# A Mamba-style layer on eight cores: y formed as channels by tokens from B^T C, without states

## The edit

The hidden tiles are turned as before, but all four chunks are scaled by their factors in one operation and nothing is split. For each group B^T C is formed for all four chunks (`cross`); the three ahead stay as `cbT`, the own one is masked. y of a tile comes out as channels by tokens (`form_y`): three matmuls of the scaled inputs with `cbT`, and one with the decay matrix for each of the tile's two heads. The gate is formed in the same orientation, tile by tile with its weights as stationary operand; C is projected without a split from own tokens. The decays' differences move from VectorE (128 operations) to GpSimd (except in group 0), the clamp at zero becomes an absolute value on ScalarE; the skip term goes to GpSimd, tile by tile. The sum of squares is made by a reduction on VectorE and a matmul with ones. The core of the diff:

```diff
-            def turn_b(g):
+            def cross(g):
+                o = turn_bank(g * TURNS)
                 pe.wait_ge(silu, g * NT + 2)
-                for c in range(PRE):
-                    nc.tensor.transpose(o[:, c * P:(c + 1) * P], bT[:, c * P:(c + 1) * P], id_sb[:, :])
-                nc.tensor.matmul(o[:, OWN:], bT[:, OWN:], cT[:, g % 2, :], start=True, stop=True
-                                 ).then_inc(turn, 1)
+                for c in range(NC):
+                    ins = nc.tensor.matmul(o[:, c * P:(c + 1) * P], bT[:, c * P:(c + 1) * P], cT[:, :],
+                                           start=True, stop=True)
+                ins.then_inc(turn, 1)
...
-            def gate_half(g, h):
...
-                for k in range(KD):
-                    ins = nc.tensor.matmul(o[:, :], hTo[:, k, :], wg[:, g % 2, k, hs(h)],
-                                           start=(k == 0), stop=(k == KD - 1))
+            def gate_tile(k):
...
+                for kd in range(KD):
+                    ins = nc.tensor.matmul(gbank[:, q * P:(q + 1) * P], wgt[:, k % NGW, kd, :],
+                                           hTo[:, kd, HIST:], start=(kd == 0), stop=(kd == KD - 1))
+                ins.then_inc(gt, 1)
...
-            def to_state(g, h):
-            def across(g, h):
-            def within(g, h):
-            def turn_y(g, h, part=0):
...
+            def form_y(k):
+                g, j = divmod(k, CT)
+                a, q = divmod(k, CT // 2)
+                pe.wait_ge(hev, k + 1)
+                pe.wait_ge(mm, a + 1)
+                pe.wait_ge(cbe, g + 1)
+                if q == 0:
+                    need(pe, p1, a)
+                    need(pe, p2, a)
+                cols = slice(q * P, (q + 1) * P)
+                src = hin[:, k % NIN, :]
+                for c in range(PRE):
+                    nc.tensor.matmul(past[:, cols], src[:, c * P:(c + 1) * P], cbT[:, c * P:(c + 1) * P],
+                                     start=(c == 0), stop=(c == PRE - 1))
+                for i in range(2):
+                    lo = (2 * j + i) * P
+                    ins = nc.tensor.matmul(own[i * HD:(i + 1) * HD, cols],
+                                           src[:, OWN + i * HD:OWN + (i + 1) * HD],
+                                           dec[:, g % 2, lo:lo + P], start=True, stop=True)
+                ins.then_inc(yd, 1)
...
+                if n > 0 and n % NT == 1:
...
+                    for k in range(KD):
+                        ins = nc.tensor.matmul(bank[m % 2][:, 0:HIST + P], wcc[:, g % 2, k, :], hTo[:, k, :],
+                                               start=(k == 0), stop=(k == KD - 1))
...
+            def sum_squares(g, where):
+                pe.wait_ge(red, 2 * (g + 1))
+                pe.wait_ge(s_onec, 1)
+                for h in range(2):
+                    ins = nc.tensor.matmul(where[:, 0:1], sqs[:, h, :], onec[:, :], start=(h == 0), stop=(h == 1))
+                ins.then_inc(nrm, 1)
...
+            def magnitude(g, h):
...
+                nc.scalar.activation(heads(g, h), heads(g, h), ACT.Abs).then_inc(dab, 1)
...
-            def hidden_lo(g, t):
-            def log_decay(g, h):
...
+            def take_hidden(k):
...
+                V.tensor_tensor(hin[:, k % NIN, :].rearrange("p (c h n) -> p c h n", c=NC, h=2),
+                                bank[2 + i % 2][:, :].rearrange("p (c h n) -> p c h n", c=NC, h=2),
+                                tmq[:, 0:NC, 2 * k:2 * k + 2].unsqueeze(3).to_broadcast([P, NC, 2, HD]),
+                                ALU.mult).then_inc(hev, 1)
+            def take_own(a):
...
+                V.tensor_tensor(zz[:, :], own[:, :], tiles4(dT, a).rearrange("p j n -> p (j n)"), ALU.add
+                                ).then_inc(p1, 1)
+            def take_past(a):
...
+                V.tensor_tensor(yv[:, half(a)], past[:, :], tiles4(ecsb, a).rearrange("p j n -> p (j n)"),
+                                ALU.mult).then_inc(p2, 1)
+            def add_parts(a):
...
+                V.tensor_tensor(yv[:, half(a)], yv[:, half(a)], zz[:, :], ALU.add).then_inc(p3, 1)
+            def reduce_squares(a):
...
+                V.tensor_reduce(sqs[:, a % 2, :], sq[:, half(a)].rearrange("p (j t) -> p t j", j=CT // 2),
+                                mybir.AxisListType.X, ALU.add).then_inc(red, 1)
...
-            def own_inputs(g, h):
-            def add_parts(g, h):
...
+            def skip_part(k):
+                n = tile_of(k)
+                pool.wait_ge(silu, n + 1)
+                need(pool, p1, 2 * (k // CT - 1) + k % CT // (CT // 2) + 1)
+                G.tensor_scalar(dT[:, k % CT, :], conv[:, n % NCV, OWN:], tab(k // CT, CD + k % CT), None,
+                                ALU.mult).then_inc(skp, 1)
+            def difference(g, i):
+                h, lo = i // 2, i * HPG // 4
+                pool.wait_ge(ld_dec[h], 16 * (g + 1))
+                o = by_tile(dec[:, g % 2, lo * P:(lo + HPG // 4) * P])
+                lo += g * HPG
+                G.tensor_tensor(o, o, tmq[:, F_CS, lo:lo + HPG // 4].unsqueeze(2)
+                                .to_broadcast([P, HPG // 4, P]), ALU.subtract).then_inc(dm, 1)
...
                 for t in range(NT):
+                    n = g * NT + t
+                    if n > 1:
+                        project(n)
...
+                    if hidden_of(n - 2) is not None:
+                        turn_hidden(hidden_of(n - 2))
+                    if t == 3:
+                        cross(g)
+                    if g > 0 and t in (2, 4, 6, 8):
+                        project_out((g - 1) * NPAIR + (t - 2) // 2)
+                    for k in outputs_at(n):
+                        form_y(k)
+                    if t > 1:
+                        gate_tile(g * CT + t - 2)
```

More of the change, by code:

```diff
@@ L51 @@
 HIST = TAPS
-NRAW, NW = 4, 3
+NRAW, NW = 4, 4
+NGW = 4
 NCV = 4
@@ L72, with hidden_of, tile_of, split_of @@
 ).convert(kind=np.polynomial.Polynomial, domain=[-1, 1], window=[-1, 1]).coef.tolist()
-def build(nc, x, live, lora_gate, norm_w, w_tiles, w_gate, conv_tab, dt_bias, a_log, d_skip, w_out,
-          ffn_w, ffn_b, lora_a, lora_b, lora_as, lora_bs, ident, causal, rank_sel, cs_scr, out):
+def hidden_of(n):
+    g, t = divmod(n, NT)
+    return g * CT + t - 2 if 0 <= n < NTILES and t > 1 else None
+def tile_of(k):
+    return k // CT * NT + 2 + k % CT
+def split_of(n):
+    g, t = divmod(n, NT)
+    return 1 + g * NS + (t - 1 if t > 1 else 0)
+def done_projection(i):
+    return 1 if i == 0 else (i - 1) // NS * NT + (i - 1) % NS + 2 + ((i - 1) % NS > 0)
+def turn_of(k):
+    return k // CT * TURNS + 1 + k % CT
+def outputs_at(n):
+    first = {NT - 3: [0], NT - 2: [1, 2], NT - 1: [3], NT: [4, 5], NT + 1: [6], NT + 2: [7]}
+    if n <= NT + 2:
+        return first.get(n, [])
+    k = hidden_of(n - Y_LAG)
+    return [] if k is None else [k]
+def build(nc, x, live, lora_gate, norm_w, w_tiles, w_c, w_gate, conv_tab, dt_bias, a_log, w_out,
+          ffn_w, ffn_b, lora_a, lora_b, lora_as, lora_bs, ident, causal, rank_sel, cs_scr, ecs_scr, out):
     with ExitStack() as ctx:
@@ L84, in build @@
         bank = [ctx.enter_context(nc.psum_tensor(f"bank{i}", [P, 512], F32)) for i in range(8)]
+        past, own, gbank = bank[4], bank[5], bank[6]
         id_sb = sb("id_sb", [P, P])
@@ L141, in build @@
[L141 to L151, removed]
+        hin = sb("hin", [P, NIN, NC * P])
@@ new lines, in build @@
+        dT = sb("dT", [P, CT, P])
+        ecsb = sb("ecsb", [P, CT, P])
+        zz = sb("zz", [P, HALF])
+        gy = sb("gy", [P, 2 * GC])
+        sg, yv = gy[:, 0:GC], gy[:, GC:]
+        sq = sb("sq", [P, GC])
+        sqs = sb("sqs", [P, 2, P])
+        dec = sb("dec", [P, 2, HPG * P])
+        px = gy[:, :].rearrange("p (c d) -> p c d", c=NC)
+        hflat = hin[:, :, :].rearrange("p i n -> p (i n)")
+        xn = hflat.rearrange("p (c d) -> p c d", c=NC)
+        pe_, pp, prelu, pdt = (gy[:, i * SEQ:(i + 1) * SEQ] for i in range(4))
@@ L152, in build @@
         cuts = np.cumsum([0] + 2 * [SEQ] + 2 * [OWN] + [P]).tolist()
-        pa, pcs, pdec, pdtd, pecs = (hin[:, i:j] for i, j in zip(cuts[:-1], cuts[1:]))
+        pa, pcs, pdec, pdtd, pecs = (hflat[:, i:j] for i, j in zip(cuts[:-1], cuts[1:]))
         ones = cbm[:, :]
[L155 to L158, removed]
+        lsel = zz[:, :].rearrange("p (k n) -> p k n", k=KD)
@@ L159, in build @@
+        ra, rb = sq[0:2 * RANK, 0:D], sq[0:2 * RANK, D:2 * D]
+        la = dec[:, 1, :].rearrange("p (k i) -> p k i", k=KD)
+        lb = rawo[:, :, :].rearrange("p a n -> p (a n)").rearrange("p (k o) -> p k o", k=KD)
         products = yv.rearrange("p (i o) -> p i o", i=2)
         x1T = conv[:, 0, :].rearrange("p (k t) -> p k t", k=KD)
-        biasb = hc[:, 0:D]
-        s_const, s_id, s_nw, s_dtb, s_mix = (sem(n) for n in "s_const s_id s_nw s_dtb s_mix".split())
+        biasb = zz[:, :]
@@ L166, in build @@
```

(208 more changed lines are left out.)

699 lines of the change are left out of this document (219 added, 480 removed).

## The computation

```python
h = x * rsqrt(mean(x*x) + EPS) * norm_w
gate, hBC, dt = split(h @ in_proj_w.T)                 # 8192, 8192 + 2*1024, 128
hid, B, C = split(silu(causal_conv(hBC, conv_w, conv_b)))
dt = softplus(dt + dt_bias);  A_full = -exp(A_log) * dt
hc = hid * dt                                          # per head
A_cs = cumsum(A_full, axis=tokens_of_chunk)
M = einsum('ihn,jhn->ijh', C, B) * exp(segsum(A_full)) # lower triangle
Y_diag = einsum('ijh,jhp->ihp', M, hc)
states = einsum('lhn,hl,lhp->hpn', B, decay_to_end, hc)# of the chunks before
Y_off  = einsum('lhn,hpn,hl->lhp', C, prev_states, exp(A_cs))
y = Y_diag + Y_off + Dp * hid
yg = y * silu(gate)
y = yg * rsqrt(mean_of_group(yg*yg) + EPS) * gnorm_w
x = layernorm(2*x + y @ out_proj_w.T)
x = layernorm(x + x @ (kernel + lora terms) + bias)
```

## Baseline

| | before |
|---|---|
| time, median of 3 runs (range) | 527.21 us (527.09 to 529.05) |
| span of the profiled execution, slowest core | 526.5 us |
| TensorE matmuls busy | 472.0 us (90%), 2,142 records |
| TensorE weight loads busy | 356.8 us (68%) |
| VectorE busy | 439.9 us (84%) |
| ScalarE busy | 297.5 us (57%) |
| GpSimd busy | 276.2 us (52%) |
| DMA | 69.00 MB, mean 131 GB/s |
| chain that ended last | TensorE 57%, VectorE 33% |
| low parts of the hidden inputs on VectorE (`hdl`) | 52.0 us |
| granted TensorE clock, this core | 0.952 of full |

### Its profile

One profiled execution on the slowest core, in us unless ns is written; L12 is line 12 of the kernel. 1 busy time (PEld: TensorE's weight loads), 2 busy tenths in 40 slices (PEclk: granted clock), 3 DMA queues, 4 the chain that ended last, 5 costly groups with the idle time before them and its releaser, 6 DMA issues.

```text
span 526.5 us, 6860 instructions; the slowest of 8 cores (506.5 to 526.5 us)
## 1 busy us (share of the span) xinstructions
PE 472.0 (90%) x2142; PEld 356.8 (68%) x2142; DVE 439.9 (84%) x758; ACT 297.5 (57%) x533; POOL 276.2 (52%) x215
## 2 busy tenths in 40 slices
PE   2879989997999889997999799997999799996965
PEld 1647568775886678775886588675877588755741
DVE  2596699879996999699996999699997999998852
ACT  3534567564855585465764495566646485737410
POOL 5502444553754566445655386445646385636540
PEclk9998989998999989998999999998999899999686
DMA  8947244434335414533344413633453432311200
GB/s 206 296 168 254 70 136 141 172 110 158 102 112 201 151 60 137 219 120 119 122 151 151 159 46 114 221 120 120 141 179 102 160 90 80 112 63 59 80 20 21
DMA packets 24596, 69.00 MB, mean 131 GB/s; under 512 B 3216, under 2 KB 3744, under 8 KB 23152
## 3 DMA queue, kind: packets, MB, share of 16 engines
q1 hardware_dynamic: 24144, 67.95, 38.3%
q10 hardware_dynamic: 288, 0.52, 0.4%
q0 software_dynamic: 128, 0.09, 0.2%
HBM read 68.22 MB, written 0.33 MB: 130 GB/s over the span
## 4 chain that ended last, share of the span: by engine, by line
PE 57%; DVE 33%; issue 4%; ACT 2%; DMA 2%; SPq 0%; POOLq 0%; DVEq 0%; POOL 0%; ACTq 0%
PE bank L321 13%; PE bank L323 13%; PE bank L322 13%; DVE dec L854 12%; DVE conv L809 9%; PE bank L381 5%; PE bank L412 5%; PE bank L366 3%; PE bank L401 2%; DMA rawc<-w_tiles 2%; DVE hin L825 2%; DVE hdl L836 2%; DVE sg L959 2%; DVE ygl L895 2%; PE bank L572 1%
## 5 line engine op out<-in xcount | busy, mean ns | idle before, releaser
L809 DVE SCALAR_TENSOR_TENSOR conv<-bank,ctab,conv 128x511 f32<-128x511 f32 (+3 forms) x240 | 169.5, 706 | 44.2 <-ACT conv L608 37.7
L1084 POOL TENSOR_TENSOR wcl<-rawc,wch 128x512 fp32r<-128x512 f32 x81 | 110.4, 1366 | 163.5 <-ACT wch L584 163.0
L321 PE MATMUL bank<-hTh,wch 128*128 128x512 f32 (+1 forms) x324 | 140.7, 434 | 28.4 <-DVE conv L809 26.7
L323 PE MATMUL bank<-hTh,wcl 128*128 128x512 f32 (+1 forms) x324 | 127.8, 394 | 0.0
L322 PE MATMUL bank<-hTl,wch 128*128 128x512 f32 (+1 forms) x324 | 127.4, 393 | 0.0
L608 ACT ACTIVATE conv<-bank,ctab 128x512 f32<-128x512 f32 x80 | 59.6, 744 | 77.0 <-PE bank L323 76.9
L321 PEld LDWEIGHTS bank<-hTh,wch 128*128 128x128 f32 x324 | 64.3, 198 | 49.9 <-issue 35.6
L1090 POOL TENSOR_TENSOR wol<-rawo,woh 128x1024 fp32r<-128x1024 f32 x30 | 72.4, 2412 | 23.2 <-ACT woh L594 21.7
L322 PEld LDWEIGHTS bank<-hTl,wch 128*128 128x128 f32 x324 | 64.8, 200 | 16.0 <-issue 5.0
L323 PEld LDWEIGHTS bank<-hTh,wcl 128*128 128x128 f32 x324 | 63.9, 197 | 13.6
L854 DVE TENSOR_SCALAR dec<-dec,tmq 128x128 f32<-128x128 f32 x128 | 67.5, 598 | 0.0
(11 more groups left out here) (139 smaller groups left out, 679.0 us busy)
## 6 DMA issues: line engine op xcount, KB each, us to landing
rawc<-w_tiles SPq DMA_DIRECT2D x81, 256.0 KB, 3.0
wg<-w_gate SPq DMA_DIRECT2D x32, 512.0 KB, 4.5
rawo<-w_out SPq DMA_DIRECT2D x32, 512.0 KB, 3.5
dec<-cs_scr SPq DMA_DIRECT2D x8, 1024.0 KB, 6.9
dec<-lora_a SPq DMA_DIRECT2D x1, 1024.0 KB, 11.8
ysv<-lora_b SPq DMA_DIRECT2D x1, 1024.0 KB, 13.5
weff<-ffn_w SPq DMA_DIRECT2D x1, 1024.0 KB, 16.2
sg<-x ACTq DMA_DIRECT2D x2, 256.0 KB, 6.6
```

The costliest lines, as they stand in the source:

```text
L321: nc.tensor.matmul(out_, wh, xh, start=first, stop=False)
L323: return nc.tensor.matmul(out_, wl, xh, start=False, stop=last)
L809: V.scalar_tensor_tensor(out=o, in0=i, scalar=tab(g, w + TAPS - 1 - s), in1=o, op0=ALU.mult, op1=ALU.add).then_inc(done, 1)
L1084: G.tensor_tensor(wcl[:, m % NW].rearrange("p k n -> p (k n)"), rawc[:, m % NRAW, :], wch[:, m % NW].rearrange("p k n -> p (k n)").bitcast ...
```

## Expected

The prediction took TensorE to set the pace, its other time being mostly waits for the convolution. From 527 us it took 6 (TensorE's work), 20 (waiting for VectorE) and 6 (last chain): 495 us, range 468 to 529.

## Timing with the edit

Faster: a run takes 0.61% less time than it did.

The changed kernel takes 524.84 us (median of 5 runs, 524.4 to 525.33) against 527.21 us: 0.9939 of the time before, 95% interval 0.9917 to 0.996. It is faster by 0.6%, not by the 6% that was forecast. In single runs of some kernels one die shows a lower granted clock than the other and the time is some 7% longer; such runs are left out.

The account below looks back on a forecast made before the run.

Parts of the forecast that it names:

- TensorE's work falls by 0.7 us a group: TensorE, each of eight groups: 19 us of work goes, 18.4 us comes; 6 us less in all.
- The price of a new record: TensorE, each group: about 160 unsplit float32 records of 128 columns at 0.115 us each, 18.4 us.
- the pieces that go: TensorE, each group: gate 6.9 us, heads' own part 3.4, state sums 4.1, state's use 1.7, C 1.7, turns 1.3: 19.
- the 6.9 us that were forecast: TensorE, each group: the old gate in eight matmuls, 16 records at about 0.43 us, goes.
- Of the 26.7 us of waiting for VectorE, 20 are won: TensorE's wait before projections' first matmuls: VectorE, freed of 67.5 us of decays' differences, seldom holds it; 20 us won.
- The last chain is shorter by 6 us: End of the kernel, TensorE busy 25.38 of 37 us: without state and turn of y, perhaps 6 us less.
- The way to a slower kernel: TensorE's small matmuls: weight loads don't hide, a 128-column record takes 0.148 us, adding 42 us, ending at 537; slower 0.15.
- nearly the time before: Whole kernel: the outcome of the same time as before, given a chance of 0.05 beside faster 0.80 and slower 0.15.

## Looking back

### Why the prediction was wrong

**The main cause.** The time hardly moved because the change gave back, on TensorE, what it won by freeing VectorE. In the kernel before, VectorE formed the decays' differences in two lots of eight operations a group, and the second lot (4.98 us) stood ahead of the convolution that the next projection needs. TensorE waited 3.6 us there and then lost 1.5 us at half clock: 5.1 of 58.1 us. The change removes that. But TensorE's work at full clock rose from 53.0 to 54.4 us a group, new waits took 2.5 us, and a group ended at 56.9 us; the first group grew from 50.0 to 64.4 us. When only those differences and their clamp were moved off VectorE, and the old form with state, splits and turns was kept, the kernel took 498.8 us against 524.8 with the whole change and 527.2 before. So this relief of VectorE is worth 28 us, and the rest of the change costs 26 beside it: between the two profiles 19.6 us in the six middle groups and 13.2 in the first one, less 6.0 at the start and the end. Of these 26 us, moving two of VectorE's operations up in its order won back 11.3, and fetching one load earlier 5.8; the two were not run together, and no run isolates the rest.

**TensorE's work falls by 0.7 us a group: wrong in sign, by small terms.** The price of a new record was right: 0.115 us was forecast for an unsplit float32 record of 128 columns, and the 160 new records take 18.3 us a group, 0.115 us each; in the gate's rows they start 0.112 us apart. The Trainium skill ("TensorE: Matmul & The Clock Gate", section "LDWEIGHTS (loading the stationary operand)") gives a load's time in ns as its columns divided by 1.2, which makes an estimate of 107 ns for 128 columns. The trace agrees: records of 64 moving columns started 0.108 us apart in the kernel before, those of 128 columns 0.112 in the changed one, both with 128 columns of stationary operand.

The balance was wrong: it counted only what goes and what comes, without the sum of squares (0.4 us a group), and took what stays as unchanged. By the distances between starts, on the slowest core of each kernel, the pieces that go sum to 18.1 us a group, not 19, and those that come to 18.7. The turns of the hidden tiles, which stay, take 3.6 us for 3.1, and the nine projections 26.2 for 25.9 at full clock. How the 1.4 us divide among these stays open, since the border between two operations can be drawn in two ways. In the kernel before, the eight records of half a gate begin at 159.21 us and start 0.43 us apart; the projection behind them reads:

```profile
162.24 0.79 PE L321 MATMUL bank<-hTh,wch 128*128 128x512 f32 x1
162.87 0.39 PE L322 MATMUL bank<-hTl,wch 128*128 128x512 f32 x1
```

The gate's last record starts 0.03 us ahead of the projection's first, whose successor then comes 0.63 us later, where behind a turn it is 0.31. With 0.43 us for each of its 16 records the gate took the 6.9 us that were forecast; by the next start it took 6.1, and the projections the rest. Leaving out half of the gate's records took 22 us off the changed kernel, which shows that these records are on the path.

**Of the 26.7 us of waiting for VectorE, 20 are won: the wait went, the win did not stay.** The wait ahead of projections fell from 28.4 to 2.7 us. But all idle time of TensorE from the first B^T C to the end only fell from 33.8 to 32.8 us, so 1 us was won, not 20 (in the six middle groups 6.5: 21.5 became 15.0). In the place of the old wait TensorE waits, in each group, 0.84 us for decays times B^T C, 1.21 us for the adding of a group's output, which frees the output's bank, and 0.42 us for scaled inputs. All of these end on VectorE, which works through its list in order and has the needed operation late in it. With the operations behind the first two waits moved up in VectorE's order the kernel took 513.6 us: 11.3 us of the lost gain lay in the order of two operations.

**The last chain is shorter by 6 us: near in size, but moved.** From the start of the last group's B^T C to the end it takes 77.2 us for 85.6, although the output projection now waits 6.6 us there for GpSimd to form the low part of its weights (what this wait is worth was not tested). In exchange y and gate are formed already in the first group, which the forecast didn't count: 50.0 us became 64.4. About 7 of these 14.4 are work that used to come a group later (a core without the wait for the load took 56.7 us). The rest is one late load: the gate's weights, now needed tile by tile from the start, landed 9.76 us after their issue behind other transfers, TensorE waited 1.9 us, and its clock stood at half for 10 us. With that one load ahead of the others the kernel took 519.1 us.

**The half clock was not in the sum.** The window before the change showed a clock of 0.97 where 1.00 is possible, 1.8 us in 60, and the forecast didn't use it. It is the price of the long wait: matmuls 0.43 us apart behind it, 0.23 otherwise, and a clock of 1.00 in the same stretch once the differences alone had left VectorE. The Trainium skill (the same page, section "HAM oscillation — how this bites in real kernels") describes a kernel in which every wait for data is followed by work at the low clock; here the wait of 3.6 us in each group agrees, and after waits of 0.4 to 1.2 us in the changed kernel's steady groups the clock stayed at 1.00. A wait need not last 3.6 us for this: on core 5 of the changed kernel the first group's only wait of that stretch, 1.7 us for decays times B^T C, was followed by half clock too.

**The way to a slower kernel did not come.** It was that weight loads don't hide and a record of 128 columns takes 0.148 us, which would end at 537 us; the records took 0.115 us. What came, nearly the time before, had been given a chance of 0.05.

### What to carry to other kernels

Where one engine is busy nine tenths of the time and a second one holds it up once in each round, look at what stands ahead of the late operation in the second engine's list: moving that alone to a third engine was worth 28 us here, more than the rebuilt algorithm. When matmuls are cut into smaller ones, add up both sides by the distance between starts, borders included, and what the change does to the matmuls that stay: 19 against 18.4 us is no gain to bank on. A stage that moves from the last round to the first isn't saved, and here it needed its data while earlier transfers kept the DMA engines fully busy.

### What was not expected of the hardware

An operation of VectorE with two inputs from SBUF can be held until GpSimd's running one ends. VectorE's timeline in the changed kernel (three of the four operations for the low parts of y), then GpSimd's:

```profile
262.54 1.75 DVE L817 SCALAR_TENSOR_TENSOR ygl<-gy,ctab,ygh 128x128 fp32r<-128x128 f32 x1 [0.24 <-ACT ygh L639]
...
264.21 1.38 DVE L817 SCALAR_TENSOR_TENSOR ygl<-gy,ctab,ygh 128x128 fp32r<-128x128 f32 x1
...
265.51 0.34 DVE L817 SCALAR_TENSOR_TENSOR ygl<-gy,ctab,ygh 128x128 fp32r<-128x128 f32 x1
```

```profile
261.76 2.38 POOL L1001 TENSOR_TENSOR wol<-rawo,woh 128x1024 fp32r<-128x1024 f32 x1
264.07 1.36 POOL L995 TENSOR_TENSOR wcl<-rawc,wch 128x512 fp32r<-128x512 f32 x1
```

The first ends 0.15 us after GpSimd's subtraction (264.29 and 264.14), the second 0.16 us after the next (265.59 and 265.43), and the third, with nothing beside it, takes 0.34. Of the 64 operations of this kind on that core, 23 overlap one of GpSimd, and 22 of these end 0.15 us after it; the other 41 take 0.34 to 0.35 us. The Trainium skill ("GPSIMD Engine Reference", section "Specifications") says that GpSimd shares its SBUF interfaces with VectorE and contends with operations of two SBUF inputs; these rows agree, and the contention looks like waiting rather than slowing. In the kernel before, the first operand came from PSUM and the operation took 0.344 us on average; with both out of SBUF it averages 0.669.

Matmuls with 64 columns of stationary operand, whose outputs go to different halves of PSUM's partitions, ran nearly in pairs: four such records of two heads start at 229.95, 229.96, 230.11 and 230.12 us and span 0.44 us, with 0.30 us for one. At the 0.112 us between starts of the gate's records, four would span about 0.6 us (an estimate).
